# One channel half of the r mix in a two-layer transformer kernel: from VectorE and ScalarE to scaled weights on TensorE

**Trace summary.** The page is one execution under the profiler, slowest core; times in us unless marked ns, Lnnn a source line. Parts: engine busy times, 40 slices in busy tenths (PEclk is TensorE's granted clock), DMA queues, the critical chain, the costliest instruction groups (busy, mean ns, idle before and its releaser), DMA issues. The chain is left out here.

```text
span 2102.1 us, 29724 instructions
## 1 busy us (share of the span) xinstructions
PE 1637.4 (78%) x10510; PEld 935.8 (45%) x10510; DVE 1336.3 (64%) x2869; ACT 1393.0 (66%) x1258; POOL 272.9 (13%) x356
## 2 busy tenths in 40 slices
PE   4549698896978979788766378988889588998883
PEld 4323243332433334243321257776667435565552
DVE  1747558575574755658321457777775389999975
ACT  0079999999999999999998233333332265666520
POOL 0103223132221313223111100000000000000000
PEclk9889999999999999999998779898999688888886
DMA  3300000000000000000000200000000000000100
GB/s 115 127 1 1 1 1 1 2 1 2 1 1 2 1 2 1 2 2 1 1 1 0 78 1 8 9 8 8 8 8 1 20 1 20 20 20 20 40 21 21
DMA packets 30851, 30.49 MB, mean 15 GB/s; under 512 B 2628, under 2 KB 29936, under 8 KB 30704
## 3 DMA queue, kind: packets, MB, share of 16 engines
q1 hardware_dynamic: 30704, 28.57, 4.4%
HBM read 20.08 MB, written 8.49 MB: 14 GB/s over the span
## 5 line engine op out<-in xcount | busy, mean ns | idle before, releaser
L387 ACT ACTIVATE a_TP<-SC 128x2048 f32<-128x2048 f32 x288 | 571.6, 1985 | 117.4 <-PE SC L493 117.3
L393 ACT ACTIVATE a_TP<-a_TP 128x2048 f32<-128x2048 f32 x288 | 583.0, 2025 | 0.0
L515 PE MATMUL OB<-a_TP,a_VA 128*17 128x512 f32 (+3 forms) x3072 | 323.5, 518 | 4.2 <-POOL a_TP L362 4.2
L493 PE MATMUL SC<-a_QT,a_KT 64*128 64x512 f16 (+3 forms) x1536 | 183.4, 340 | 176.3 <-ACT a_TP L387 174.4
L362 POOL TENSOR_SCALAR_AFFINE_SELECT a_TP<-a_TP 128x512 f32<-128x512 f32 x256 | 190.3, 762 | 714.8 <-ACT a_TP L393 714.8
L493 PEld LDWEIGHTS SC<-a_QT,a_KT 64*128 64x128 f16 x1536 | 53.1, 96 | 400.7 <-ACT a_TP L387 373.2
L444 PE MATMUL AUX<-a_WQKV,a_HT 128*128 128x512 f32 x256 | 127.4, 625 | 4.9 <-DVE a_VR L681 3.8
L515 PEld LDWEIGHTS OB<-a_TP,a_VA 128*17 128x17 f32 x3072 | 62.1, 98 | 137.6 <-issue 107.0
L712 DVE COPY a_OS<-OB 128x512 f32<-128x512 f32 x64 | 43.9, 687 | 124.5 <-PE OB L515 123.6
L687 DVE COPY a_KT<-AUX 128x1024 f16<-128x1024 f16 x64 | 44.3, 692 | 107.2 <-PE AUX L459 107.2
L459 PE MATMUL AUX<-ident,a_QKS 128*128 128x128 f16 x1024 | 70.9, 224 | 13.0 <-DVE a_VR L681 12.8
(11 more groups left out here) (309 smaller groups left out, 3102.5 us busy)
## 6 DMA issues: line engine op xcount, KB each, us to landing
X<-in_L_attn_x_dram SPq DMA_DIRECT2D x8, 1024.0 KB, 5.3
out_dram<-t_EKV SPq DMA_DIRECT2D x8, 1024.0 KB, 4.4
wmod<-in_L_wmod_dram SPq DMA_DIRECT2D x2, 1536.0 KB, 8.2
r_ROWS<-mod_dram SPq DMA_DIRECT2D x8, 384.0 KB, 6.6
r_N<-in_L_ffn_W_dram SPq DMA_DIRECT2D x2, 640.0 KB
r_NQ<-in_L_ffn_W_qkv_dram SPq DMA_DIRECT2D x1, 768.0 KB
r_N<-in_L_ffn_W_dram SPq DMA_DIRECT2D x1, 682.0 KB
a_Z<-in_L_attn_w_q_dram SPq DMA_DIRECT2D x1, 256.0 KB, 2.9
```

Source lines behind the costliest of these rows:

```text
L387: nc.scalar.activation(TP[:, u % NTP], SC[:], ACT.Tanh, scale=1.0 / (50.0 * DK ** 0.5 * SPLIT_SCALE ** 2)).then_inc(s_th, 1)
L393: nc.scalar.activation(t, t, ACT.Exp, scale=50.0).then_inc(s_ex, 1)
L493: last = nc.tensor.matmul(SC[:, j, at:at + n], KT[rows, pair, i * P:(i + 1) * P], QT[rows, pair, n0:n0 + n], start=True, stop=True)
L515: last = nc.tensor.matmul(OB[m % 2][32 * j:32 * j + DK + 1, to:to + n], VA[:, i, 4 * q + j, :], TP[:, u % NTP, j, at:at + n], start=(i == ...
```

**Starting point.**

| | us |
|---|---|
| median of 3 runs | 2103.35 |
| lowest, highest | 2099.89, 2110.06 |
| profiled execution: device time | 2103.94 |
| profiled execution: span of the trace | 2102.1 |
| TensorE (PE) busy in the span | 1637.4 (78%) |
| VectorE (DVE) busy | 1336.3 (64%) |
| ScalarE (ACT) busy | 1393.0 (66%) |
| mean granted TensorE clock, share of full | 0.896 |

**Reference program.**

```python
xx = jnp.pad(x, ((0, 0), (1, 0), (0, 0)))[:, :-1]          # x one step earlier
xk = x * time_mix_k + xx * (1 - time_mix_k)
xv = x * time_mix_v + xx * (1 - time_mix_v)
xr = x * time_mix_r + xx * (1 - time_mix_r)
k = jnp.einsum('btc,dc->btd', xk, Wk)
v = jnp.einsum('btc,dc->btd', xv, Wv)
sr = jax.nn.sigmoid(jnp.einsum('btc,dc->btd', xr, Wr))
rwkv = sr * _wkv(time_decay, time_first, k, v)             # a scan over time for each channel
return jnp.einsum('btd,cd->btc', rwkv, Wo)
```

**Patch.** For r, only the first half of the input channels is still mixed by ScalarE and VectorE. The second half goes to TensorE as two products, of the current step with weights scaled by mix and of the earlier step with weights scaled by (1 - mix), all summed in the same PSUM bank: three products for each 512 columns in place of two. The scaled weights are made once, ahead of the batches. XR has one half in place of two.

```diff
@@ tiles
-        XR = sb("XR", [P, 2, T])
+
+        XR = sb("XR", [P, 1, T])
+        WR2 = sb("WR2", [P, 2, D])
@@ TensorE, project(m, name, before)
                             for c in range(2):
-                                for h in range(2):
-                                    last = nc.tensor.matmul(BK[n][2 * o + c][:, :], WT[:, m, h, o * P:(o + 1) * P],
-                                                            MIXED[n][m][:, h, c * 512:(c + 1) * 512],
-                                                            start=(h == 0), stop=(h == 1))
+                                cols, rows = slice(c * 512, (c + 1) * 512), slice(o * P, (o + 1) * P)
+                                parts = [(WT[:, m, h, rows], MIXED[n][m][:, h, cols]) for h in range(1 if m == 2 else 2)]
+                                if m == 2:
+                                    parts += [(WR2[:, k, rows], HT[n][:, 1, 1 - k + c * 512:1 - k + (c + 1) * 512])
+                                              for k in range(2)]
+                                for k, (wt, x) in enumerate(parts):
+                                    last = nc.tensor.matmul(BK[n][2 * o + c][:, :], wt, x, start=(k == 0),
+                                                            stop=(k == len(parts) - 1))
@@ ScalarE, other(m)
-                        for h in range(2):
+                        for h in range(1 if m == 2 else 2):
                             last = nc.scalar.activation(MIXED[n][m][:, h, :], HT[n][:, h, 0:T], ACT.Identity,
                                                         scale=OMC[:, m, h:h + 1])
@@ VectorE, before the batches
                 dve.wait_ge(s["weightsT"], 1)
+                dve.wait_ge(s["omc"], 1)
+                nc.vector.tensor_scalar(WR2[:, 0, :], BK[1][2][:, D:2 * D], COL[:, 4, 1:2], None, ALU.mult)
+                nc.vector.tensor_scalar(WR2[:, 1, :], BK[1][2][:, D:2 * D], OMC[:, 2, 1:2], None, ALU.mult)
```

**Effect.** The kernel now needs 1.3% more time.

| | before | after |
|---|---|---|
| median of 4 runs, us | 2104.70 | 2131.36 |
| lowest to highest, us | 2099.89 to 2110.06 | 2123.46 to 2144.11 |
| span of the profiled execution, us | 2102.1 | 2142.3 |
| TensorE busy in it, us | 1637.4 | 1689.6 |
| VectorE busy in it, us | 1336.3 | 1328.0 |

The ratio after to before is 1.0132, 95% interval 1.0075 to 1.0188: slower, by 26.7 us between the medians. The two profiled executions are 40.2 us apart, but 14.6 us of that passed before the second layer began, in code that is the same in both; mean granted clock up to 1660 us was 0.92 before and 0.89 after. So the spans are compared from the landing of the output weights Wo on, the last thing that the second layer's start waits for.

A forecast was written before the change was run, and what follows sets the result against it. TensorE's loop was taken to bound the last stage, going from 47.3 to 50.7 us a batch. 7 x 3.43 = 24.0 us, less some slack and about 1.2 us twice, was taken as +22 us: 2125 us, range 2116 to 2134.

The forecast's parts named there:

- Which engine leads: Last stage: TensorE's and VectorE's loops are almost equal; TensorE's takes 47.3 us a batch, VectorE leads in neighbouring batches.
- The price of the products: TensorE's loop, before the output projection: eight more records cost 3.43 us in each of seven later batches, 24.0 us.
- What slack hides of it: Batches led by VectorE hide some of the added TensorE time; their slack is 0.4 to 1.5 us, estimated from spacing.
- What VectorE gives back: Prologue, led by VectorE: the removed pass of r's mix gives back about 1.2 us twice.
- The strongest way to the other side: VectorE's list sets all batches, TensorE has room for 3.4 us: 9.6 us go, 2093.8 us; faster by over 0.5%: 0.03.
- The 0.76 us wait before the add: In one 47.25 us batch VectorE waits 0.76 us for the output projection, taken as speaking against VectorE setting all batches.

**Why the prediction was right.**

The change made the kernel 26.7 us slower (2104.70 to 2131.36 us), and the forecast was 2125 us with a range of 2116 to 2134. The main cause is that the third product for r stands on TensorE's loop, which already set the length of every batch (the r stage went from 6.87 to 10.30 us), while the mixing pass that it replaces stood where VectorE waited anyway. With the three products and all mixing passes kept the kernel took 2133.51 us; with the passes gone and two products it took 2101.92 us, beside 2103.59 us for the kernel before.

**Which engine leads.** The forecast read two nearly tied loops, TensorE at 47.3 us a batch and VectorE just under it, with VectorE leading the batches in which it had no idle time before the residual add. That step failed. In the kernel before, the add starts 0.15 to 0.16 us after the end of the output projection in each of the first six batches of the loop, whether VectorE had waited for it (0.3, 0.8 and 0.8 us) or not (three times). Between the router products and the add TensorE's list has no gap. Leave out of each interval between adds the three TensorE stages that vary with the clock, and 28.07 or 28.08 us remain in each of the first five. So TensorE set every batch of the loop, at 45.8 to 47.5 us by the clock it was granted, and VectorE was at most level with it. With the change VectorE stood idle 3.0 to 4.7 us before the add in all seven batches.

**The price of the products.** Four more for each batch, 3.43 us, seven batches, 24.0 us: this term was right. The r stage went from 6.87 to 10.30 us in five of the seven, from 6.87 to 10.49 in one, and in the first, where the old one had caught some of the low clock, from 7.81 to 10.54. With a fourth product it went to 13.73 us, so a record of this product costs 0.43 us each time. The two products that read HT, one column apart, cost the same as each other and as the one that reads the mixed half.

**What slack hides of it.** The forecast held that batches led by VectorE would hide 0.4 to 1.5 us each, estimated from their spacing. Nothing was hidden: without the three stages that vary, five intervals grew by 3.43 to 3.45 us and one by 3.62 us. The shorter spacing that was read as slack was the granted clock. That the six intervals grew by 19.9 us in place of 20.6 is the clock as well: the three stages took 0.9 us less in sum.

**What VectorE gives back.** The forecast took 1.2 us twice in the first batches. It was once. The second batch's r mix stands on the chain of waits, 1.20 us in place of 2.39; the first batch's is done while TensorE makes the k products. With the passes kept the time from the landing of Wo to the first add was 90.7 us, and 88.1 us with the change, but 1.7 us of that are the same r products at a granted clock of 0.86 in place of 1.00.

The strongest way to the other side was put as VectorE's list setting all batches, so that 8 x 1.2 = 9.6 us would go. It was not open. In the loop the pass stands behind the residual add and in front of VectorE's wait for the router's logits, 1.0 to 1.7 us long already. With the passes gone and two products that wait was 2.92 us in place of 1.73 us in the batch compared, and the batches kept their lengths to 0.01 us from the second interval on. The 0.76 us wait before the add, which the forecast held against the rival, was not the row that decides it; the idle time before the logits' copy was, and the distance from the projection's end to the add.

**How the sum came out.** The terms named, 24.0 less 2.4 and less what slack hides, come to under 21.6 us, and the forecast took 22 without a reason for the difference. What the change itself costs by the runs is 24.0 - 1.2 = 22.8 us. The second layer of the profiled executions grew by 25.6 us: 1.6 us up to the first add (r of the second batch 2.7, the pass -1.2, other shifts 0.1), 19.9 us in the six intervals and 4.0 us from the seventh add to the end. So some 2.8 us more than the work are clock and small shifts, for which the forecast had no term. That its number came so near is in part luck.

The last 4.0 us are no work that the change added. TensorE does the same there in all these kernels, and its four stages took 5.39, 9.15, 1.97 and 5.36 us before and 6.27, 9.93, 3.58 and 6.08 us with the change; the last batch's 16 transposes ran at a granted clock of 1.00 and of 0.54. With the passes kept these transposes took 3.58 us as well, with a fourth product 1.98 us. That the low clock falls there with the change in every execution was not shown, nor what moves it. It is also one reason why the fourth product added 18.8 us in the profiled second layer and not 24: its seven r stages grew by 23.8 us, but 3.9 us came back behind the loop and 1.3 us in the three varying stages within it.

The Trainium skill, page "TensorE: Matmul & The Clock Gate", section "What's actually happening", says that the array runs at one of two levels, 1.2 or 2.4 GHz, set by how busy it has been. On the two levels this case's trace agrees: with the change the first 3.5 us of k in one batch were granted 0.50 and the v products behind them 1.00, and by that rule a value in between, as the 0.54 above, is a mean over both. That the busy share decides between them is not to be seen in these rows: the router products in front of that k kept TensorE busy 6.10 of 6.10 us at 0.56, and those of the next batch 6.90 of 6.90 us at 0.50.

**What to carry to other kernels.**

When work moves from one engine to another in a staggered pipeline, find the wait that follows the removed piece on its own engine. If it waits there for the engine that gets the new work, as it did here in every batch of the kernel before, the removal is worth nothing, however busy the engine looks: VectorE was busy 92% of the time in the loop before (313.6 us of 340), and with the pass gone and two products, the 1.2 us taken from a batch turned into 0.85 to 1.21 us more idle time in five of the six.

That an engine has no idle time before a step does not show that it sets the pace. Look whether the other engine's list has gaps, and how long after its last stage the shared step starts. If batches of the same instructions differ in length, take the stages that vary with the clock out of each before you read the difference as slack: here 45.8 to 47.5 us became 28.07 or 28.08 us.

**What the runs showed of the hardware.**

The lengths of equal batches differ by the clock. Between adds, five batches of the kernel before, with the same instructions, took 45.8 to 47.5 us; with the change five took 48.56 to 50.95 us, and with two products and half of r's mix 43.7 to 47.5 us. The transposes of the new x varied from 1.97 to 3.50 us, the router products from 5.27 to 7.00 us, the k products from 8.05 to 9.58 us, the rest of a batch hardly at all. In one batch after, the first 3.5 us of k ran at a granted clock of 0.50, right behind router products and gate transposes, and the v products of the same batch at 1.00. How much of the low clock a batch catches moved it by up to 3.8 us, as much as the change itself costs it.

With equal code in the first layer, the second began at 1668.6, 1672.2, 1673.6, 1676.8 and 1683.2 us in the five profiled executions. The two profiled executions alone would have shown 40.2 us for a change of some 26 us; the one after, 2144.11 us, was the slowest of its four.
